# Second attention of a two-block transformer: scores from 96-row stacked operands instead of 32-row strips, and value products taken two steps at a time

### Which function is being tuned?

```python
# x: (8, 512, 512) fp32. Block 0: conditioned single-head attention and MLP.
# Block 1: conditioned attention with 16 heads of 32, and MLP. The change is in block 1's attention:
xn = layer_norm(x, norm1_g, norm1_b) * (1 + scale_msa[:, None, :]) + shift_msa[:, None, :]
q = (xn @ Wq).reshape(B, N, H, D).transpose(0, 2, 1, 3)        # H = 16, D = 32, N = 512, B = 8
k = (xn @ Wk).reshape(B, N, H, D).transpose(0, 2, 1, 3)
v = (xn @ Wv).reshape(B, N, H, D).transpose(0, 2, 1, 3)
q = q * cos + rotate_half(q) * sin
k = k * cos + rotate_half(k) * sin
attn = softmax(jnp.einsum('bhnd,bhmd->bhnm', q, k) * D ** -0.5, axis=-1)
out = jnp.einsum('bhnm,bhmd->bhnd', attn, v).transpose(0, 2, 1, 3).reshape(B, N, C) @ Wo
x = x + gate_msa[:, None, :] * out
```

### What does the change do?

The rotated Q and K are no longer kept as fp32. Each is split into a high and a low fp32r part (ScalarE rounds, GpSimd subtracts). For each head, transfers then stack the parts over 96 rows: Q as high, high, low and K as high, low, high, so that one matmul over 96 rows gives high·high + high·low + low·high. Minus the maximum becomes row 96 of the Q stack, against a row of ones in the K stack, so that the transposed scores are one matmul over 97 rows. That is 24 transfers of 64 KB per head group and sequence. The stacks have two slots, used in turn by head group.

Each psum bank now holds one head's tile: scores use banks 0 and 1 in turn, transposed scores 2 and 3, units 4 and 7, denominators 5, values 6. Maxima and exponentials are taken over 512 elements each instead of 1,024. The 16 score tiles of the next group are issued 4, 6, 6 and 0 in the four steps of a group. Value products run in every second step, two steps' worth together, followed by half of the denominators. GpSimd sums tile 0 with 1 and tile 2 with 3 in place, in all groups.

```diff
+UNITS = [(0, "V", 1), (0, "V", 2), (1, "Q", 2), (2, "K", 2), (3, "V", 3), (4, "O", 0), (5, "Q", 3), (6, "K", 3),
+         (7, "O", 1), (8, "O", 2), (9, "Q", 4), (10, "K", 4), (11, "O", 3), (13, "Q", 5), (14, "K", 5), (15, "V", 4)]
+LATE = (1, 5)
+UNIT_BANK = (4, 7)
+S_TILES = [range(0, 4), range(4, 10), range(10, 16), range(0)]
...
+            def stacks(n, g):
...
+                sp.wait_ge(c_lo, 2 * turn + 2)
+                for h in range(HG):
+                    rows = slice(HD * h, HD * h + HD)
+                    for x, (dst, parts) in enumerate(((QT[slot], (0, 0, 1)), (KT[slot], (0, 1, 0)))):
+                        for i, part in enumerate(parts):
+                            sp.dma_start(dst[HD * i:HD * i + HD, h].bitcast(F32), SPLIT[x][part][rows].bitcast(F32)).then_inc(c_stack[x][h], 16)
...
+                    if t == 2:
+                        if ahead:
+                            rope(g + 2, 0)
+                            low(g + 2, 0)
+                        for half in range(2):
+                            sum_01(g, half)
+                    if t == 3 and ahead:
+                        rope(g + 2, 1)
+                        low(g + 2, 1)
...
-                    dve.reduce_max(MX1[:, g % 2, t, half], PS[:, bank:bank + 2, :], AX.X).then_inc(c_max, 1)
+                    dve.reduce_max(MX1[:, g % 2, e:e + 1], PS[:, e % 2, :], AX.X).then_inc(c_max, 1)
...
-                    act.activation(PT[:, t, 2 * pair:2 * pair + 2], PS[:, bank:bank + 2, :], ACT.Exp, scale=SCALE1).then_inc(c_exp, 1)
+                    act.activation(PT[:, t, h], PS[:, 2 + h % 2, :], ACT.Exp, scale=SCALE1).then_inc(c_exp, 1)
...
+                    if t == 3 and ahead:
+                        high(g + 2, 1)
...
-                    for h in range(HG):
-                        rows = slice(HD * h, HD * h + HD)
-                        pe.matmul(PS[:, bank[h // 2] + h % 2, :], k[rows, P * t:P * t + P], q[rows, :], start=True, stop=False)
-                    for h in range(HG):
-                        rows = slice(HD * h, HD * h + HD)
-                        mm = pe.matmul(PS[:, bank[h // 2] + h % 2, :], ONES_R[rows, :], MR[rows, :], start=False, stop=True)
...
+                def scores(g, e):
...
+                    since(pe, c_max, TILES * turn + e - 1)
+                    pe.matmul(PS[:, e % 2, :], QT[slot][0:96, h, P * s:P * s + P], KT[slot][0:96, h], start=True, stop=True).then_inc(c_s, 1)
+
+                def scores_t(c, h):
...
+                    since(pe, c_exp, STEPS * TT * n + HG * c + h - 1)
+                    pe.matmul(PS[:, 2 + h % 2, :], KT[slot][0:97, h, P * t:P * t + P], QT[slot][0:97, h], start=True, stop=True).then_inc(c_st, 1)
...
                 for c in range(STEPS):
                     g, t = divmod(c, TT)
...
+                    scores_t(c, 0)
+                    scores_t(c, 1)
+                    if c == 8:
+                        transpose_next(range(2, KC))
+                    for u in units_at(c, False):
+                        unit_part(u, range(2))
+                    if t in (1, 2):
+                        for e in tiles[:2]:
+                            scores(g + 1, e)
+                    if t == 3 and not (last and g == KC - 1):
+                        transpose_m(g + 1)
+                    scores_t(c, 2)
+                    scores_t(c, 3)
+                    if c == 7:
+                        transpose_next(range(2))
+                    for u in units_at(c, False):
+                        unit_part(u, range(2, KC))
+                    for e in tiles[2:4] if t else tiles[:2]:
+                        scores(g + 1, e)
+                    if t % 2:
+                        if c > 1:
+                            attend(n, c - 2)
+                        elif not first:
+                            attend(n - 1, STEPS - 1)
                         attend(n, c - 1)
+                    if t == 1 and not (first and g == 0):
+                        denominators(n - (g == 0), (g - 1) % KC, 1)
+                    if t == 3:
+                        denominators(n, g, 0)
+                    for e in tiles[4:] if t else tiles[2:4]:
+                        scores(g + 1, e)
+                    for u in units_at(c, True):
+                        unit_part(u, range(KC))
```

More of the change, by code:

```diff
@@ L73, with units_at @@
 ROTATE_HALF = [2 * d + 1 for d in range(HD // 2)] + [2 * d for d in range(HD // 2)]
[L76 to L111, removed]
+UNITS = [(0, "V", 1), (0, "V", 2), (1, "Q", 2), (2, "K", 2), (3, "V", 3), (4, "O", 0), (5, "Q", 3), (6, "K", 3),
+         (7, "O", 1), (8, "O", 2), (9, "Q", 4), (10, "K", 4), (11, "O", 3), (13, "Q", 5), (14, "K", 5), (15, "V", 4)]
+LATE = (1, 5)
+UNIT_BANK = (4, 7)
+STEPS = 16
+TILES = HG * TT
+S_TILES = [range(0, 4), range(4, 10), range(10, 16), range(0)]
+def units_at(c, late):
+    return [u for u, x in enumerate(UNITS) if x[0] == c and (u in LATE) == late]
 def build(nc, a):
@@ L511, in sum_01 @@
                 def sum_01(g, half):
                     heads = slice(2 * half, 2 * half + 2)
[L514 to L525, removed]
+                    pool.wait_ge(c_exp, STEPS * TT * n + TILES * g + HG + 2 * half + 2)
@@ L527, in c_body @@
                 if first:
                     for i in range(2):
-                        rope(i, 0)
-                        rope(i, 1)
+                        for x in range(2):
+                            rope(i, x)
+                            low(i, x)
                 for c in range(STEPS):
                     g, t = divmod(c, TT)
[L533 to L542, removed]
-                        rstd(seq(*nxt))
+                    ahead = not (last and g + 2 >= KC)
+                    if t == 0 and not (first and g == 0):
+                        for half in range(2):
+                            sum_23(n - (g == 0), (g - 1) % KC, half)
@@ new lines, in c_body @@
+                    if c in (5, 8, 9, 12) and not first:
+                        add_residual(phase, n - 1, [(5, 8, 9, 12).index(c)])
+                    if c == 5:
+                        rstd(seq(*nxt))
+                    if t == 2:
+                        if ahead:
+                            rope(g + 2, 0)
+                            low(g + 2, 0)
+                        for half in range(2):
+                            sum_01(g, half)
+                    if t == 3 and ahead:
+                        rope(g + 2, 1)
+                        low(g + 2, 1)
@@ L544, in c_body @@
                 if last:
+                    for half in range(2):
+                        sum_23(n, KC - 1, half)
                     add_residual(phase, n)
@@ L830, in gated, with gated_unit @@
                     tmp_free(phase, turn, t)
-                    dve.tensor_tensor(TMP[PC][t % 2], PS[:, bank, :], GATE, ALU.mult).then_inc(tmp_rdy, 1)
+                    dve.tensor_tensor(TMP_C, PS[:, bank, :], GATE, ALU.mult).then_inc(tmp_rdy, 1)
+                def gated_unit(t):
+                    if not first:
+                        u = [x[1:] for x in UNITS].index(("O", t))
+                        gated(n - 1, t, UNIT_BANK[u % 2])
                 def invert(n, g):
@@ L850, in c_body @@
                 if first:
-                    rotate(0, 0, 7)
-                    rotate(0, 1, 6)
-                    rotate(1, 0, 7)
-                    for c in range(-TT, 0):
-                        maximum(c, 0)
-                        maximum(c, 1)
-                        if c == -TT:
-                            rotate(1, 1, 6)
-                    minus_max(0)
+                    for u, unit in zip((1, 2, 3), (("Q", 0), ("K", 0), ("Q", 1))):
+                        rotate(u, *unit)
@@ L860, in c_body @@
+                    for e in range(TILES):
+                        maximum(0, e)
+                        if e == 5:
+                            rotate(4, "K", 1)
+                    dve.wait_ge(res_done, TT * seq(PC, 0))
+                    dve.memset(KT[1][96:97].bitcast(F32), 1.0).then_inc(c_ones, 1)
                 for c in range(STEPS):
                     g, t = divmod(c, TT)
-                    if not (last and g == KC - 1):
-                        maximum(c, 0)
-                        maximum(c, 1)
-                        if t == TT - 1:
-                            minus_max(g + 1)
@@ L881, in c_body @@
-                    if c == 4:
-                        ln_norm(seq(*nxt))
-                    if c == 7:
+                    ahead = not (last and g + 2 >= KC)
+                    tiles = [] if last and g == KC - 1 else list(S_TILES[t])
+                    if c == 0 and not first:
+                        normalise(n - 1, 2)
+                        low(n - 1, 2)
+                    if c == 4:
+                        ln_variance(seq(*nxt))
+                        if not first:
+                            normalise(n - 1, 3)
+                            low(n - 1, 3)
@@ L904, in c_body @@
```

(174 more changed lines are left out.)

311 lines of the change are left out of this document (154 added, 157 removed).

### Where does the old version spend its time?

The page is one execution under the profiler, slowest core; times in us unless marked ns, Lnnn a source line. Parts: engine busy times, 40 slices in busy tenths (PEclk is TensorE's granted clock), DMA queues, the critical chain, the costliest instruction groups (busy, mean ns, idle before and its releaser), DMA issues.

```text
span 2999.3 us, 39206 instructions
## 1 busy us (share of the span) xinstructions
PE 2884.8 (96%) x14845; PEld 2035.8 (68%) x14845; DVE 1239.0 (41%) x1910; ACT 950.9 (32%) x1415; POOL 685.7 (23%) x441
## 2 busy tenths in 40 slices
PE   7999999999999999989999999999989999999998
PEld 5888887788888888744444444444437888888887
DVE  5444544532222222455665556556554322122121
ACT  1232232233323333224333333343342222222221
POOL 0010000011101111044555445454450000000000
PEclk9999999999999999999999999999999999999999
DMA  5312113411001111110011010110114110111100
GB/s 201 134 46 91 45 45 118 141 53 46 14 32 45 45 45 56 46 46 26 9 57 39 25 53 11 53 57 7 57 44 141 67 46 0 45 45 45 45 32 15
DMA packets 107148, 162.73 MB, mean 54 GB/s; under 512 B 17488, under 2 KB 34104, under 8 KB 107080
## 3 DMA queue, kind: packets, MB, share of 16 engines
q1 hardware_dynamic: 107080, 161.80, 15.9%
HBM read 127.62 MB, written 33.88 MB: 54 GB/s over the span
## 4 chain that ended last, share of the span: by engine, by line
PE 88%; DVE 4%; issue 2%; ACT 2%; DMA 1%; POOL 1%; SPq 1%; DVEq 0%; ACTq 0%; POOLq 0%
PE psum L1104 25%; PE psum L1106 23%; PE psum L1105 23%; PE psum L1374 4%; PE psum L1363 4%; PE psum L1391 4%; PE psum L1404 2%; PE psum L1156 2%; PE psum L1377 1%; DVE row_max_heads L816 1%; DVE pe_operands L760 1%; PE psum L1128 1%; ACT work L939 1%; DVE pe_operands L660 1%; POOL work L490 1%
## 5 line engine op out<-in xcount | busy, mean ns | idle before, releaser
L1104 PE MATMUL psum<-pe_operands 128*128 128x512 f32 x3200 | 1289.7, 403 | 31.3 <-DVE pe_operands L760 11.7
L1106 PE MATMUL psum<-pe_operands 128*128 128x512 f32 x3200 | 1253.2, 392 | 0.0
L1105 PE MATMUL psum<-pe_operands 128*128 128x512 f32 x3200 | 1252.5, 391 | 0.0
L1104 PEld LDWEIGHTS psum<-pe_operands 128*128 128x128 f32 x3200 | 603.2, 188 | 327.8 <-issue 152.7
L1106 PEld LDWEIGHTS psum<-pe_operands 128*128 128x128 f32 x3200 | 603.5, 189 | 129.9
L1105 PEld LDWEIGHTS psum<-pe_operands 128*128 128x128 f32 x3200 | 604.3, 189 | 114.8
L760 DVE TENSOR_TENSOR pe_operands<-work,pe_operands 128x512 fp32r<-128x512 f32 x256 | 187.6, 733 | 1014.2 <-ACT pe_operands L997 1014.2
L816 DVE TENSOR_REDUCE row_max_heads<-psum 128x2 f32<-128x1024 f32 x256 | 301.4, 1219 | 241.9 <-PE psum L1363 240.9
L1056 ACT ACTIVATE probabilities_T<-psum 128x1024 f32<-128x1024 f32 x256 | 248.3, 1023 | 462.4 <-PE psum L1377 462.4
L490 POOL TENSOR_TENSOR work<-work 128x512 f32<-128x512 f32 x128 | 174.4, 1380 | 735.5 <-DVE work L787 403.5
L994 ACT ACTIVATE work<-psum 128x512 f32<-128x512 f32 x128 | 76.6, 598 | 471.8 <-PE psum L1106 471.8
(11 more groups left out here) (98 smaller groups left out, 1751.2 us busy)
## 6 DMA issues: line engine op xcount, KB each, us to landing
work<-in_x SPq DMA_DIRECT2D x16, 1024.0 KB, 6.3
work<-x_after_a SPq DMA_DIRECT2D x16, 1024.0 KB, 6.7
weight_stage<-in_W SPq DMA_DIRECT2D x64, 256.0 KB, 3.0
work<-x_after_b SPq DMA_DIRECT2D x16, 1024.0 KB, 5.5
work<-x_after_c SPq DMA_DIRECT2D x16, 1024.0 KB, 5.6
conditioning_weights<-in_Wc SPq DMA_DIRECT2D x6, 2048.0 KB, 12.1
work<-gates SPq DMA_DIRECT2D x32, 256.0 KB, 6.2
x_after_a<-work SPq DMA_DIRECT2D x8, 1024.0 KB, 4.3
```

The lines of the kernel that those rows point to most:

```text
L1104: pe.matmul(out, xh, wh, start=start, stop=False)
L1105: pe.matmul(out, xh, wl, start=False, stop=False)
L1106: return pe.matmul(out, xl, wh, start=False, stop=stop)
```

### How fast was the old version?

| | |
|---|---|
| time, median of 3 runs | 3006.5 us (3005.01 to 3009.68) |
| time of the profiled execution | 3001.12 us |
| its span | 2999.3 us |
| mean granted TensorE clock | 0.993 of full speed |
| TensorE busy | 2884.8 us (96%) |
| VectorE busy | 1239.0 us (41%) |
| ScalarE busy | 950.9 us (32%) |
| GpSimd busy | 685.7 us (23%) |
| transfers | 162.73 MB, mean 54 GB/s |
| 1638 to 1756 us (second attention): TensorE / VectorE / ScalarE / GpSimd busy of 118.00 us | 113.54 / 69.00 / 43.93 / 57.78 us |

### What did the forecast say?

The prediction took TensorE to set the pace in the second attention, busy 113.54 of 118.00 us. From 3006.5 us it took 24 us gained in eight sequences and added 13 us for the later start: about 2996 us, range 2945 to 3036.

### What happened to the run time?

The edit cost 5.2% of the run time.

| | before | after |
|---|---|---|
| time, median | 3005.8 us, run beside the kernel after | 3162.6 us (3160.4 to 3165.8) |
| ratio | | 1.0522, 95% interval 1.0504 to 1.054 |
| span of the profiled execution | 2999.3 us | 3164.0 us |
| mean granted TensorE clock | 0.993 | 0.955 |
| TensorE busy | 2884.8 us (96%) | 2903.3 us (92%) |

The account below looks back on a forecast made before the run.

Parts of the forecast that it names:

- TensorE's work shrinks by about 12.5 us a sequence: Second attention: cheaper scores save 8.5 us a sequence, fewer strip switches, denominators and transposes an estimated 4 us more.
- The 0.15 and 0.38 us: Second attention, per step: scores of four heads go from 1.07, transposed scores from 1.30, to 0.92 us each.
- a row of four scores on two banks loses 1.2 us: Steps 0 and 2 of each head group: third and fourth scores wait for maxima, 9.6 us a sequence.
- the strongest way to the other side: Chain from K product to transfers overfills a step: 1.5 us per group, 48 us, ending about 3044 us; slower 0.37.
- 3 us less were forecast: Net per sequence in the second attention: 12.5 - 11.7 + 2 = about 3 us gained, 24 us in eight.
- the first sequence starts 13 us later: Before the first exponential, splits, 24 stacking transfers and 16 scores paced by maxima stand in a row: estimated 13 us.

### Why was the prediction wrong?

The prediction was 2996 us, a small gain; measured were 3162.6 us, a loss of 157 us. The main cause: TensorE, which set the pace before, now waits for others, above all 2.9 to 3.3 us for the stacked operands before the first score of three in four head groups, and its clock falls to 1.2 GHz in such waits. With the wait for the stacks taken away (transfers still issued, into a buffer in memory, and old operands used) the kernel took 3084.7 us, 78 us less. With the value products put back into every step as well it took 3023.2 us. These two carry 139 of the 157 us.

- **That TensorE's work shrinks by about 12.5 us a sequence** was about right. Busy time in a steady sequence is 117.68 us after and 118.15 us before. Of the first, 23.7 us passed at 1.2 GHz, of the second 3.4 us; with these halved the work is 105.8 and 116.4 us, 10.6 us less. The 0.15 and 0.38 us that the sum took as saved in a step by the two kinds of scores are real and small.
- **That a row of four scores on two banks loses 1.2 us** was right: two scores at 1757.31 us, the other two from 1758.49 us, and the next instruction at 1759.42 us, 1.19 us later than four products at 0.23 us would allow. With the stack wait gone, the value products in every step and each maximum taken over half the scores as well, the kernel gained another 20 us (3003.2 us). In step 8 of the 16 it is not the banks alone: there, in the kernel without the stack wait, a maximum stood behind 6.8 us of other VectorE work, and TensorE waited 3.5 us for it.
- **The step that failed: the wait for the stacks had no term in the sum.** It was named only as the strongest way to the other side, at 1.5 us a group and 48 us in all. The order of the chain was read rightly (GpSimd, ScalarE, GpSimd, transfers), its length was not added up: 10 us from GpSimd's first operation on K to the first score, of which 3.1 us are five issues of transfers one after another and 2.0 us the sixth, from issue to landing. The issues had no term at all. TensorE's work in between covers only about 7 us. The wait was 2.9 to 3.3 us in three of four groups, 82 us of idle time in all 32, and taking it away was worth 78 us. With the transfers begun earlier, so that the chain was 1.3 us shorter, the kernel took 3125.7 us, 37 us less.
- **The pairing of the value products** had no term either. The second set of a pair opens a new head group in the one bank of sums, which ScalarE has still to copy: 0.81 us in every group, 25.5 us in all. Placed between the scores, the same products also fill waits for maxima. With the value products alone put back into every step the kernel took 3115.9 us, 47 us less.
- **No term for the clock.** Each wait was priced at its own length. The lower clock stretches TensorE's work by 11.9 us a sequence in place of 1.7, so about 10 of the 17.3 us that a sequence takes longer. Even without the stack wait the clock stays at 0.95, and a sequence takes 127.2 us in the mean of two, 4.6 us more than before, where 3 us less were forecast. Of these 7.6 us, 5 us are the clock (0.04 of 127 us) and 3.3 us the waits before value products, to within 1 us.
- **That the first sequence starts 13 us later** was about right: 16.3 us. What follows the last transposed score takes 5.4 us longer, which had no term.
- **Load of the transfers** was not in the sum, rightly: without the wait and without the 720 later transfers the kernel took 3073.2 us, 11.5 us below the one that only lost the wait, in one execution of each.

The shares of clock and idle time above are counted from the profile; no run changed one without the other. Deeper rings of psum banks for the scores, and issuing part of the transfers from a second queue, were not tried either.

The Trainium skill says in "Perfetto Trace Analysis", Matmul Optimizations, to use all 8 psum banks to allow more overlap. The kernel does use all eight, and still waits where only one holds the sums and two hold the scores. The same page names the issuing engine's sequencer as a bottleneck of its own (Optimizing DMA Performance); here its issues of 0.6 us are part of the chain.

### What carries over to other kernels?

When an operand has to be assembled by transfers, add up the whole chain from the last producer to the first user, each issue included, and hold it against the work that stands in between; on an engine that sets the pace, a wait of 3 us also costs what follows it at half clock, here 10 us a sequence beside 18 us of idle time. Two sets of work in a row that share one accumulator bank put the copy of that bank on the path; the same work spread out fills the waits of others. Scores that get 15% cheaper are worth little if they are then tied to two single banks: the row of four scores lost 1.2 us again.

### What was not expected of the hardware?

Issuing one transfer of 64 KB from the SyncE queue took 0.59 us (median of 768), and 24 of them 15.1 us, half of the 30.7 us that a head group took before the change (122.6 / 4); the data itself landed 2.0 us after its issue. The granted clock went from 1.00 to 0.50 within an idle stretch of 3.2 us and was back at 1.00 about 6 us after its end, with TensorE busy for most of them. Shorter idle stretches also came before half clock: in the kernel before, TensorE stood idle for 1.86 us until 1707.0 us, and from 1708.7 us on its products followed each other at 0.42 us in place of 0.23. With a wait of 1.9 us in place of 3.2 us, the clock of a steady sequence rose only from 0.90 to 0.92.
